# A gated graph network on one core: order of work in the border items, and which engine sums the first layer's state

**Profiler page.** How to read it: one execution, slowest core, us unless ns; L and a number is a source line. 1 busy time by engine, 2 the same in 40 slices (tenths; PEclk the granted TensorE clock), 3 DMA queues, 4 the chain that set the end, 5 groups by cost and what they waited for, 6 DMA issues and landing times.

```text
span 1780.6 us, 37307 instructions
## 1 busy us (share of the span) xinstructions
PE 1696.5 (95%) x13739; PEld 1338.2 (75%) x13739; DVE 1547.0 (87%) x2801; ACT 1274.6 (72%) x2502; POOL 1030.7 (58%) x820
## 2 busy tenths in 40 slices
PE   7899999999999999999999999999999999999997
PEld 4677777777777787777777778777777877777775
DVE  7888988889898898988889898898988989888877
ACT  6677676867777777676767767677677776868674
POOL 5547466565655657566465655646556475654642
PEclk9999999999999999999999999999999999999998
DMA  5234333433243434333433333433333342433231
GB/s 156 76 73 106 73 83 92 99 91 88 62 115 76 104 81 99 74 86 89 101 89 95 60 97 94 95 84 75 103 82 97 84 107 70 86 89 75 45 78 48
DMA packets 337870, 154.80 MB, mean 87 GB/s; under 512 B 270672, under 2 KB 321104, under 8 KB 337744
## 3 DMA queue, kind: packets, MB, share of 16 engines
q1 hardware_dynamic: 337744, 152.88, 35.7%
HBM read 69.47 MB, written 16.78 MB: 48 GB/s over the span
## 4 chain that ended last, share of the span: by engine, by line
PE 31%; DVE 29%; issue 16%; POOL 14%; ACT 8%; DMA 2%; DVEq 0%; SPq 0%; ACTq 0%; POOLq 0%
PE agg_ps L1362 5%; PE agg_ps L1364 5%; POOL hT_lo L476 4%; POOL ta_lo L482 4%; DVE r_sb L985 4%; DVE r_sb L977 3%; DVE n_sb L964 3%; PE b_ps L1315 2%; POOL nat_lo L518 2%; DVE ta_sb L930 2%; DVE n_sb L970 2%; PE b_ps L1318 2%; PE b_ps L1317 2%; DVE pn_ps L1023 2%; ACT r_sb L627 2%
## 5 line engine op out<-in xcount | busy, mean ns | idle before, releaser
L482 POOL TENSOR_TENSOR ta_lo<-ta_sb,ta_hi 128x256 f16<-128x256 f32 x384 | 311.1, 812 | 158.1 <-ACT ta_hi L613 157.4
L476 POOL TENSOR_TENSOR hT_lo<-hT,hT_hi 128x1024 f16<-128x1024 f32 x95 | 202.2, 2128 | 296.3 <-ACT hT_hi L608 296.3
L1362 PE MATMUL agg_ps<-mask,nat_hi 128*128 128x512 f16 x768 | 291.3, 379 | 5.4 <-DMA nat_lo<-hT_lo 5.4
L1364 PE MATMUL agg_ps<-mask,nat_lo 128*128 128x512 f16 x768 | 291.4, 379 | 0.0
L488 POOL TENSOR_TENSOR th_lo<-th_sb,th_hi 128x512 f16<-128x512 f32 x96 | 118.3, 1233 | 260.2 <-ACT th_hi L618 260.2
L608 ACT ACTIVATE hT_hi<-hT 128x1024 f16<-128x1024 f32 x95 | 100.4, 1057 | 169.9 <-DVE hT L995 169.6
L1315 PE MATMUL b_ps<-th_hi,wh_hi 128*128 128x256 f16 x576 | 157.7, 274 | 51.7 <-POOL ta_lo L482 42.3
L627 ACT ACTIVATE r_sb<-stage,bsum,gate_unscale 128x256 f32<-128x256 f32 x96 | 57.4, 598 | 170.5 <-DVE stage L1028 170.5
L637 ACT ACTIVATE n_sb<-n_sb,bih_sb,gate_unscale 128x512 f32<-128x512 f32 (+1 forms) x193 | 155.8, 808 | 27.3 <-DVE n_sb L970 26.7
L930 DVE SCALAR_TENSOR_TENSOR ta_sb<-agg_ps,c_sb 128x256 f32<-128x256 f32 x192 | 80.6, 420 | 100.8 <-ACT agg_hi L646 99.1
L613 ACT ACTIVATE ta_hi<-ta_sb 128x256 f16<-128x256 f32 x384 | 158.1, 412 | 4.2 <-DVE ta_sb L930 3.4
(11 more groups left out here) (237 smaller groups left out, 6156.1 us busy)
## 6 DMA issues: line engine op xcount, KB each, us to landing
adj_in<-adj SPq DMA_DIRECT2D x32, 1024.0 KB, 7.8
x_in<-x SPq DMA_DIRECT2D x32, 512.0 KB, 4.1
x_out<-x SPq DMA_DIRECT2D x32, 512.0 KB, 5.0
out<-x_out SPq DMA_DIRECT2D x31, 512.0 KB, 3.2
nat_hi<-hT_hi SPq DMA_TRANSPOSE x64, 3.1
nat_lo<-hT_lo SPq DMA_TRANSPOSE x64, 3.1
stage<-w_t SPq DMA_DIRECT2D x3, 256.0 KB, 5.9
stage<-wih_t SPq DMA_DIRECT2D x2, 384.0 KB, 4.0
```

Of the source, the lines that this page charges most:

```text
L476: pool.tensor_tensor(hT_lo[m][(l + 1) % 2][:, :, :], hT[m][:, :, :], hT_hi[m][(l + 1) % 2][:, :, :], ALU.subtract).then_inc(h_lo_ready, 1)
L482: pool.tensor_tensor(ta_lo[:, k, :], ta_sb[:, k, :], ta_hi[:, k, :], ALU.subtract).then_inc(ta_lo_ready[k], 1)
L1362: pe.matmul(agg_ps[:, j, :], nat_hi[m][:, j, c, :], mask[m][:, c, :], start=c == 0, stop=False)
L1364: mm = pe.matmul(agg_ps[:, j, :], nat_lo[m][:, j, c, :], mask[m][:, c, :], start=False, stop=c == SC - 1)
```

**Starting point.**

| what | before |
| --- | --- |
| median of 3 runs | 1778.93 us (1778.88 to 1782.56) |
| profiled execution, its own time | 1782.46 us |
| its span | 1780.6 us |
| TensorE matmul busy | 1696.5 us, 95% |
| VectorE busy | 1547.0 us, 87% |
| ScalarE busy | 1274.6 us, 72% |
| GpSimd busy | 1030.7 us, 58% |
| state's low part, GpSimd L476 | 95 times, mean 2128 ns |
| first layer's state summed, GpSimd L470, 128x1024 f32 | 30 times, mean 2562 ns |
| granted TensorE clock | 0.995 |

**Computes.**

```python
h = relu(layernorm(x))                     # x: (32, 512, 256)
A = (adj != 0)                             # (32, 512, 512)
for i in range(3):
    aggr = einsum('bst,bsd->btd', A, h @ weight[i])
    i_r, i_z, i_n = split(aggr @ w_ih.T + b_ih, 3)
    h_r, h_z, h_n = split(h @ w_hh.T + b_hh, 3)
    r = sigmoid(i_r + h_r)
    z = sigmoid(i_z + h_z)
    n = tanh(i_n + r * h_n)
    h = (1 - z) * n + z * h
return x + h
```

**Change tried.** Three things. In the border items GpSimd makes T4's low part before the state's low part, ScalarE takes the first reset gate before the state's high part, and VectorE takes the corner sum ahead of the first candidate gate. The first layer's state of the second and later pairs is summed by VectorE between the two steps of `weigh`, no longer by GpSimd behind the third low part. In the first item the shared sums come before two low parts of weights, and GpSimd's `ln_lo(0, 1)` comes after T4's low part.

```diff
 # GpSimd
-            def sum_h0(p, m, first=False):
-                if not first:
-                    pool.wait_ge(h_new, items(p - 1, m))
-                pool.wait_ge(turned[m], turns(p, 0))
-                pool.tensor_tensor(state(m, 0, first)[:, :, :], hT_hi[m][0][:, :, :], hT_lo[m][0][:, :, :],
+            def sum_first(m):
+                pool.wait_ge(turned[m], turns(0, 0))
+                pool.tensor_tensor(hT[m][:, :, :], hT_hi[m][0][:, :, :], hT_lo[m][0][:, :, :],
                                    ALU.add).then_inc(h0_summed, 1)
 # first_item
                 ta_low(0, 0, T3)
-                ln_lo(0, 1)
                 formh_low(3)
                 form_low(3)
                 ta_low(0, 0, T4)
-                sum_h0(0, 1, True)
+                ln_lo(0, 1)
+                sum_first(1)
 # item
                 ta_low(p, q, T3)
-                if q == 0:
-                    sum_h0(p, 1)
-                if q == ITEMS - 1 and not last:
-                    sum_h0(p + 1, 0)
-                state_lo(*before(p, q))
-                ta_low(p, q, T4)
+                if q in (0, ITEMS - 1):
+                    ta_low(p, q, T4)
+                    state_lo(*before(p, q))
+                else:
+                    state_lo(*before(p, q))
+                    ta_low(p, q, T4)
 # ScalarE, item
-                state_hi(*ended, first)
-                act.wait_ge(rz11_ready, items(p, q))
-                r_gate(a_ps, 0, 0)
+                if q in (0, ITEMS - 1):
+                    act.wait_ge(h_new, items(*ended))
+                    act.wait_ge(rz11_ready, items(p, q))
+                    r_gate(a_ps, 0, 0)
+                    state_hi(*ended, first)
+                else:
+                    state_hi(*ended, first)
+                    act.wait_ge(rz11_ready, items(p, q))
+                    r_gate(a_ps, 0, 0)
 # VectorE
+            def sum_h0(p, m):
+                dve.wait_ge(turned[m], turns(p, 0))
+                dve.tensor_tensor(h0T[m][:, :, :], hT_hi[m][0][:, :, :], hT_lo[m][0][:, :, :],
+                                  ALU.add).then_inc(h0_summed, 1)
+
-            def weigh(p, q, early):
+            def weigh(p, q, early, last=False):
                 ...
                                          op0=ALU.mult, op1=ALU.subtract).then_inc(dif_ready, 1)
+                if q == ITEMS - 1:
+                    sum_h0(p + 1, 1)
+                if q == ITEMS - 2 and not last:
+                    sum_h0(p + 1, 0)
                 dve.wait_ge(z_sig[0][1], items(p, q))
 # first_item
+                shared_sum(0, 0)
+                shared_sum_n(0, 0)
                 rawh_low_last()
                 raw_low_last(0)
-                shared_sum(0, 0)
-                shared_sum_n(0, 0)
 # item
+                if q in (0, ITEMS - 1):
+                    corner_sum(p, q)
                 dve.wait_ge(n11_ready, items(p, q))
                 gate_n(p, q, 0, 0, an_ps)
                 pre_n(p, q, 0, 0, an_ps)
                 if offset:
                     ln_offset(p + 1, (q - 2) // 2)
-                corner_sum(p, q)
+                if q not in (0, ITEMS - 1):
+                    corner_sum(p, q)
                 corner_sum_n(p, q)
```

More of the change, by code:

```diff
@@ L578, in _ @@
             formh_low(0)
-            sum_h0(0, 0, True)
+            sum_first(0)
             form_low(0)
@@ L1089, in item @@
                 ta3_sum(p, q)
-                weigh(*ended, first)
+                weigh(*ended, first, last)
                 if q in (0, ITEMS - 1):
```

**Outcome.** Change in run time: +4.7%.

The changed kernel took 1864.49 us (median of four runs, 1862.96 to 1866.0) against 1779.82 us before (median of the four runs beside it): a ratio of 1.0473, 95% interval 1.0455 to 1.0491. It is 4.7% slower, where 1744 us was forecast. The profiled execution's span grew from 1780.6 to 1861.1 us, by 80.5 us.

What follows compares the result with a forecast made beforehand. TensorE, busy 95% of the span, was taken to set the time: 42 us of waits removed, less 8 us for VectorE's sum, plus about 1 us in the first item, gave 35 us saved, 1744 us, range 1733 to 1763.

Steps and rivals of the forecast that it cites:

- some 42 us of TensorE's waiting for T4's low part go: Border items: GpSimd makes the aggregate's fourth low part about 6 us earlier, removing up to about 42 us of TensorE waits.
- the corner sum then comes last, and moves forward too: Border items: the product's other operand, the corner sum, would arrive last, so it moves ahead of a gate; no cost entered.
- no later product reads the states put off: Border items: the states put off are the last layer's, which no later product reads; no cost entered.
- the sum on VectorE takes 1.2 to 1.5 us and gives back some 8 us: VectorE's added sum, twice a pair: 1.2 to 1.5 us each, costing some 0.5 us a pair, 8 us in all.
- The way to the other side that I named: VectorE limits TensorE in 31 border items, 2 us each: 62 us lost against 42 won, about 1799 us; slower given 0.06.
- The first item: First item: the shared sum comes sooner, gaining about 1 us.

**Why the prediction was wrong.**

The forecast was 1744 us, 35 us faster; measured were 1864.49 us, 85 us slower (4.7%).

**The main cause.** In the border items (items 0 and 5 of a pair) the change moved two things towards each other. Four of VectorE's instructions moved forward, because the corner sum, and a gate that ScalarE now takes sooner, fill what was idle time before VectorE's first gate: th2 and th4 (sums of quarters of the state, for the next item), the corner gate and the corner candidate sum; GpSimd's low part of the old state moved back, because ScalarE now takes a gate before the state's high part. They met. Those four VectorE instructions read two f32 operands from SBUF, as GpSimd's low parts do, and each was held until the GpSimd instruction beside it had ended: in one border item GpSimd's three low parts end at 941.73, 943.03 and 945.29 us and th2, the gate and th4 at 942.01, 943.30 and 945.57. On average th2 went from 492 to 1463 ns and th4 from 413 to 2052 ns, 30 times each, and the four together, in all items, from 119 to 228 us. VectorE then comes late to the next item, and TensorE waits 88.4 us in all for the aggregate's low part instead of 9.1 us. The test of it: with plain copies in place of the transposes the changed kernel took 1855.68 us; with GpSimd alone made to wait until VectorE had passed those instructions, and then to make the low parts of th and of the state in the other order, it took 1777.80 us, and th2 and th4 were back at 415 and 419 ns.

The Trainium skill, "SBUF — State Buffer", section "Who interferes with whom", says that a VectorE instruction with two SBUF inputs contends with a GpSimd instruction that reads SBUF, and that one with at most one SBUF input does not (outside its two-port modes). The Trainium skill, "SBUF — State Buffer", section "Summary: rules for kernel authors", says that of the two the second one to issue is blocked until the first has finished. The trace agrees: the gates that take one operand from PSUM stay at 474 to 476 ns on average, while the corner gate, the same operation on a copy in SBUF, rises from 477 to 683 ns.

**That some 42 us of TensorE's waiting for T4's low part go: right.** That wait went from 42.3 us in 31 places to 1.2 us in one. It was the right wait to remove, and the change removes it. The forecast called it nearly all of TensorE's visible waiting, which it was not: 42.3 us were half of the 84.1 us in which TensorE stood idle.

**That the corner sum then comes last, and moves forward too: the step that failed.** The sum of the forecast put nothing against this move. I counted the move as pure gain, by the durations that VectorE's instructions had in the old order. Those durations were not properties of the instructions: th2, the gate and th4 took 0.4 to 0.5 us because little of GpSimd's work lay beside them: in the item that the forecast read GpSimd stood idle from 902.22 to 903.64 us, and they ran from 902.02 to 903.24. With the old order put back on VectorE and ScalarE, and T4's early low part and VectorE's sum kept, the kernel with copies took 1765.32 us, 8.1 us less than its base of 1773.46 us. The changed kernel with copies took 1855.68 us, so the part of the change that I took as help cost 90.4 us.

**That no later product reads the states put off, so that the sum has no term for them: true of the data, not of the time.** No wait of TensorE for the late low part shows among its waits; it did its harm by running beside something else.

**That the sum on VectorE takes 1.2 to 1.5 us and gives back some 8 us: about right.** It took 1.53 us on average, and TensorE's wait for the shared sums, without the 5.4 us of the first item, rose from 2.6 to 14.1 us, where 8 us were forecast. Put alone on the kernel with copies, the sum cost 4.3 us. Given back to GpSimd in the changed kernel with copies, it brought nothing (1854.79 against 1855.68 us): VectorE then stood idle 20.4 us longer before its shared sums, and TensorE still waited 88.1 us for the aggregate's low part.

**The way to the other side that I named was the right wait with the wrong cause and too small a price.** It said that VectorE, already busy for 87% of the span, could become what TensorE waits for, at 2 us in each border item, 1799 us. TensorE does wait for VectorE, up to 3.0 us at a time, but for its blocked instructions (109.4 us) and not for the work it was given (45.9 us). And it left out the clock: after one wait of 2.90 us TensorE ran at 0.50 of its clock (1.2 of 2.4 GHz) for some 3 us, about 1.5 us on top of the wait, though after others as long it stayed at 1.00. TensorE's busy time rose by 26.7 us with the same number of products; the mean granted clock, 0.984 instead of 0.995, makes some 21 us of it, an estimate from these means and the two spans.

**The first item: right in direction.** I gave it 1 us. A wait of 5.4 us for the shared sum went, and one of 3.3 us for a low part of th came, as GpSimd, with `ln_lo` moved behind T4's low part, now waits 3.2 us for the transpose of the second graph's state before it can go on to that low part. VectorE's last step of the first update began at 63.6 us instead of 64.7, 1.1 us sooner.

**Still open.** Which of the two orders, VectorE's corner sum or ScalarE's first gate, does more of the harm. By the times in one item both may add to it. Th2 came 1.14 us sooner after the update's end (2.57 us instead of 3.71), and the state's low part 0.46 us later (1.62 instead of 1.16). The later low part is ScalarE's doing; in the sooner th2 both have a share, since before the change VectorE stood idle 1.05 us ahead of its first gate for want of ScalarE's.

**What to carry to other kernels.**

Before you move an instruction of VectorE with two SBUF operands, or any of GpSimd, lay the two engines' timelines side by side: a duration read from the old order holds only as long as its neighbour on the other engine stays where it is. VectorE's instructions that read PSUM are the ones to put beside GpSimd's long low parts; in this kernel th2 took 0.42 us on average with the old order put back, and 1.47 us in the item where it met GpSimd's low part. And a freed wait is worth its own length only if what moves into the gap does not make a longer one at the next place.

**What the runs showed of the hardware that was not expected.**

- The hold is repeated. Three VectorE instructions in a row each took the length of one GpSimd instruction (1.47, 1.37 and 2.34 us instead of 0.49, 0.47 and 0.41), as GpSimd began its next one before VectorE's next came (941.69 before 941.93, and 942.99 before 943.23 us).
- A wait of 2.90 us on TensorE was followed by some 3 us at a granted clock of 0.50 in one item and by 1.00 in another; of two waits of 2.28 us, too, one was followed by 0.50 and one by 1.00. In the kernel before, after a wait of 1.85 us, the clock stayed at 1.00.
- The sum of two f16 tiles of 128x1024 into f32 took VectorE 1.22 to 1.72 us and GpSimd 2.11 to 3.11 us over all kernels. What sets the spread was not tested.
